# A graph-network layer on one core: more second column tiles, more single rows by SyncE, pair loads by twos, smaller number loads on ScalarE

## The chip, the cores and the metric

The kernel runs on one core of one Trainium2 chip. The metric is the device time of one execution in microseconds. One execution of the kernel before was recorded by the profiler; its rows are read below.

## The reference

212,500 edges (sorted by destination) connect 12,500 nodes of 64 numbers each. Each edge makes a message from its source node, its destination node and 32 edge numbers; the messages are summed by destination, and every node is updated and normalised.

```
msg_in = jnp.concatenate([nodes[row], nodes[col], edge_features], axis=-1)
messages = relu(msg_in @ mW1 + mb1) @ mW2 + mb2
aggregated = jax.ops.segment_sum(messages, col, num_segments=12500)
upd = relu(concatenate([nodes, aggregated]) @ uW1 + ub1) @ uW2 + ub2
return _layernorm(nodes + upd)
```

In the call `row` is `src` and `col` is `dst`. All is float32.

## The kernel before, in words

**Tiles and pairs.** The edges are cut into 208 pairs (`PAIRS`) of 1024 edges, a pair into 8 tiles of 128 edges. A pair needs, per edge, `x[src] @ W_src`, `x[dst] @ W_dst` and `edge @ W_edge`, their sum through a relu, and the sum of the result over edges with equal destination. A first stage writes `x @ W_src` for all nodes to `table_src` in DRAM. Then the engines run through the pairs, fully unrolled, four buffers (`SLOTS`) deep, each engine with a `step` of its own for pair p; they meet only through semaphores.

**Who fetches the source rows.** For the first 6 pairs (`RAW`) GpSimd gathers rows of x itself and TensorE turns and multiplies them. From pair 6 on GpSimd gathers rows of `table_src`, one indirect DMA per tile (L756), 8 per pair at first. From pair 11 (`COL_FROM`) the last tile of a pair is not gathered. Its 128 source rows come in three ways: the first 12 (`COL_ROWS`) as single-row DMAs by SyncE (`load_rows`, L662); the next 60 (`COL_ACT`) as column copies by ScalarE, the last 56 by VectorE in two batches of 28 (`copy_batch`, L512). A column copy takes one 64-number column of the transposed x, which lies in SBUF as `xdeg`, to `col_x`, which TensorE then multiplies by W_src (L884). The column to copy is read at run time: `load_regs` (L494) loads the numbers from a table `col_tab` in SBUF into registers of the engine that issues the copies, 20 at a time on ScalarE (`COL_LOAD`), 28 on VectorE, and one register instruction (L510) makes the addresses of six copies (`COL_GROUP`).

**Second tiles.** In every 16th pair (`TWO_EVERY`), 28, 44, ... 204 (12 pairs, `TWO_PAIRS`), tile 6 is not gathered either (`is_two`), so GpSimd issues 6 gathers instead of 7. Its 128 columns are copied into `two_x` ahead of time, over the 16 pairs before, eight per call of `copy_two` (L449): ScalarE copies columns 0 to 63 in even steps, VectorE columns 64 to 127 in odd steps. TensorE multiplies them (L876), and VectorE's add (`add_gathered`) is split into three for such a pair (L1250, L1252, L1254).

**Order on the engines, in step p.** VectorE: add the gathered rows to the PSUM result of pair p-1 (`hid`, L1254), make the one-hot tiles of pair p (L1220), 28 copies for pair p+1, turn the destination numbers of pair p+1 into a one-hot and its count (`turned`, L1228; it waits for the pair's `dst` load and for TensorE's step p-1), add the sums of pair p-3 (L1279, L1280), 28 copies for pair p+2, in odd steps `copy_two`, and every fourth step a piece of the node update (L1344, L1348). ScalarE: relu of pair p-1 (L1061), its copies for pair p+2, in even steps `copy_two`, the first number load for pair p+3, and the copy of a window `rhs` (L1023), for which TensorE's next step waits. TensorE: sums of pair p-2 (L897, L899), `pre` of pair p+1 (L871, L884), a window (L804). SyncE, in order: the window load (L610), the pair loads of pair p+3 (`load_pair`: edges L590, destinations broadcast to 96 partitions L592), the single rows of pair p+3. GpSimd: the gathers of pair p, as soon as its slot is free, that is when VectorE's add of pair p-4 is done.

The heart of `copy_two`:

```
regs = load_regs(eng, PAIRS + 1 + TWO_PAIRS.index(at), start, TWO_PART)
of = [column(eng, reg, start + j >= COL_ROWS) for j, reg in enumerate(regs)]
for col in of:
    eng.lower_ap(col)
for j, col in enumerate(of):
    ins = copy(two_x[:, at // TWO_EVERY % 2, start + j:start + j + 1], col)
```

The functions that the change touches, and those that call them:

Of the kernel before, what the change touches and what calls it, by code (L numbers as in the profile page):

```python
# [68 lines left out]
PREP = 3  # L69
DFIRST = 6 * SLOTS  # L70
# [18 lines left out]
COL_ROWS = 12  # L89
COL_ACT = 60  # L90
COL_LOAD = 20
COL_DVE = 28
COL_GROUP = 6
DVE_FROM = COL_ROWS + COL_ACT
WORD = 4
COL_MADE = 6
TWO_EVERY = 16
TWO_AT = 12
TWO_FIRST = 28
# [10 lines left out]
assert TWO_FIRST - TWO_EVERY - 1 >= COL_FROM - 2 and TWO_FIRST % TWO_EVERY == TWO_AT and TWO_AT % 2 == 0 and TWO_EVERY * TWO_PART == P  # L110
# [6 lines left out]
def gnn_kernel(nc, x, xT, srcT, dst, dstT, edgeT, mW1, mb1, mW2T, mb2, uW1, ub1, uW2, ub2, out):  # L117
# [4 lines left out]
    with ExitStack() as ctx:  # L122
# [131 lines left out]
        dst_b_in = [sem(f"dst_b_in{i}") for i in range(SLOTS)]  # L254
        edge_in = [sem(f"edge_in{i}") for i in range(SLOTS)]
# [109 lines left out]

        def steps_for_sum(p):


            return 0 if isinstance(p, int) and p < 0 else p + 3
# [62 lines left out]
        def two_start(p):  # L432

            return (TWO_EVERY - 1 - (two_for(p) - 2 - p)) // 2 * TWO_PART

        def two_parts(p):


            return (TWO_PAIRS.index(p) + 1) * (TWO_EVERY // 2)

# [139 lines left out]
        def _(sp):  # L580
# [4 lines left out]
            def load_pair(p, it, k):  # L585

                count = count_of(p)

                after(sp, pe_steps, steps_for_pre(p - SLOTS))
                sp.dma_start(lhs[WIN:P, k, 0:count], edgeT[:, cols(p * PW, count)]).then_inc(edge_in[k], 16)  # L590
                here = dst[cols(p * PW, count)].rearrange("(a n) -> a n", a=1)
                sp.dma_start(dst_t[0:WIN, k, 0:count], here.broadcast_to([WIN, count])).then_inc(dst_b_in[k], 16)  # L592
# [28 lines left out]
            for q, m in TABLE:  # L621
                store_rows(sp, 0, q, m)
                if q == Q_DST:
                    load_dst(0)
                    sp.dma_start(w_dst[0:D, :], mW1[D:2 * D, :]).then_inc(w_dst_in, 16)
                    sp.dma_start(w_dst[D:D + 1, :], mb1).then_inc(w_dst_in, 16)
                if q == Q_PAIRS:
                    sp.wait_ge(starts_ready, 1)
                    for p in range(PREP):
                        load_window(p, 0, p)  # L630
                    for p in range(PREP):
                        load_pair(p, 0, p)
                    load_window(PREP, 0, PREP)
                    sp.dma_start(idx_all[:, FIRST * PT:EARLY * PT], srcT[:, FIRST * PT:EARLY * PT]).then_inc(idx_rest_in, 16)
# [4 lines left out]
            def step(it, k):  # L639
                if isinstance(it, int) and (it, k) == (0, 1):  # L640
                    load_dst(1)
                if (it, k) == (0, 2):
                    sp.dma_start(idx_all[:, EARLY * PT:], srcT[:, EARLY * PT:PAIRS * PT]).then_inc(idx_last_in, 16)
                if pair(it, k, -SLOTS):
                    load_window(*pair(it, k, -SLOTS))
                if pair(it, k, -PREP):
                    load_pair(*pair(it, k, -PREP))
                p = it * SLOTS + k
                if has_rows(p + PREP):
                    load_rows(p + PREP, (k + PREP) % SLOTS)  # L650

            def load_rows(p, k):

                if p == COL_FROM:
                    sp.wait_ge(cols_tabled, 4)
                sp.wait_ge(hsum_made, p - SLOTS + 1)
                if not has_rows(p - SLOTS):
                    sp.wait_ge(gath_zero, p - COL_FROM + 1)
                let(sp)
                for n, reg in enumerate(load_regs(sp, p, 0, COL_ROWS)):  # L660
                    src = sp.snap(reg, donate=True, min_val=0, max_val=N - 1)
                    sp.dma_start(gath[n:n + 1, k, COL_TILE * H:PW], table_src[bass.ds(src, 1), :]).then_inc(rows_in[k], 16)  # L662
# [12 lines left out]
            with sp.Else():  # L675

                for p in range(PREP):
                    sp.wait_ge(edge_in[p], 16)
                    sp.wait_ge(dst_b_in[p], 16)
                    sp.wait_ge(win_in[p], 16)  # L680
                sp.wait_ge(win_in[PREP], 16)
# [32 lines left out]
        def _(pool):  # L714
# [46 lines left out]
            with pool.Else():  # L761
# [3 lines left out]
                for p in range(PREP):  # L765
                    pool.wait_ge(edge_in[p], 16)
                    pool.wait_ge(dst_b_in[p], 16)
# [27 lines left out]
        def _(pe):  # L795
# [57 lines left out]
            def pre(p, it, k):  # L853
# [3 lines left out]
                pe.wait_ge(edge_in[k], it * 16 + 16)  # L857
# [136 lines left out]
        def _(act):  # L994
# [50 lines left out]
            def first_regs(p):  # L1045

                wait_cols(act, p)
                act_regs.append(load_regs(act, p, COL_ROWS, COL_LOAD))
# [21 lines left out]
            def step(it, k):  # L1070
# [9 lines left out]
                if has_cols(p + 2):  # L1080
                    if p + 2 == COL_FROM:
                        first_regs(p + 2)
                    held = act_regs.pop() + load_regs(act, p + 2, COL_ROWS + COL_LOAD, COL_LOAD)
                    copy_batch(act, nc.scalar.copy, to, COL_ROWS, held)
                    for start in range(COL_ROWS + 2 * COL_LOAD, DVE_FROM, COL_LOAD):
                        done = copy_batch(act, nc.scalar.copy, to, start, load_regs(act, p + 2, start, COL_LOAD))
                    done.then_inc(cols_act, 1)
                if p >= TWO_FIRST - TWO_EVERY - 1 and p % 2 == 0 and two_for(p):
# [56 lines left out]
        def _(dve):  # L1145
# [77 lines left out]
            def turned(p, it, k):  # L1223
                count = count_of(p)
                dve.wait_ge(dst_b_in[k], it * 16 + 16)
# [57 lines left out]
            def step(it, k):  # L1283
# [42 lines left out]
                if p >= TWO_FIRST - TWO_EVERY - 1 and p % 2 == 1 and two_for(p):  # L1326
# [114 lines left out]
```

## Time and profile before

| | us |
|---|---|
| median of 3 runs | 1902.04 (1891.63 to 1905.87) |
| the profiled execution | 1905.7 |
| its span, first to last instruction | 1903.9 |
| the column stage as used below | 150 to 1850 of the span |

How to read the rows: PE is TensorE (PEld its weight loads), DVE VectorE, ACT ScalarE, POOL GpSimd, SP SyncE; an engine's name with a q is its sequencer, which loads registers and issues DMAs. An idle time that ended with "issue" is one in which the engine waited for no semaphore that the profile shows: its own sequencer had not handed it the next instruction. "L512" is line 512 of the kernel. Copies are pipelined, so the busy times of single copies overlap: 28 of them stand in 1.78 us.

### The profile page before, as it was taken

How to read it: one execution, taken by the hardware profiler on the slowest of the kernel's cores; microseconds unless marked ns; L12 is line 12 of the kernel's file. 1: busy time of each engine (PE TensorE's matmuls, PEld its weight loads, DVE VectorE, ACT ScalarE, POOL GpSimd, SP SyncE). 2: the span in 40 equal slices, each digit the busy share in tenths (PEclk: the TensorE clock that was granted, in tenths of full speed). 3: DMA queues.
4: the chain of work that ended last, by engine and by line, in shares of the span. 5: the costliest groups of instructions: out<-in, count | busy, mean ns of one | idle time of the engine just before them, and what ended most of it. 6: DMA issues, size and time to landing. Idle time of an engine off the chain costs nothing.

```text
span 1903.9 us, 63311 instructions
## 1 busy us (share of the span) xinstructions
PE 1435.0 (75%) x8842; PEld 1335.1 (70%) x8842; DVE 1581.7 (83%) x13232; ACT 1543.3 (81%) x13345; POOL 1372.0 (72%) x1465
## 2 busy tenths in 40 slices
PE   6777776777777777877777777777777777777888
PEld 6676666766766676766776676766766666777777
DVE  5568888888888888888888888888888888888884
ACT  3258888888888888888888888888888888888884
POOL 7767777777777777777777777777777777777760
PEclk8897788778778878778877887878877878877775
DMA  9744444444444444444444444444444444444430
GB/s 225 193 122 122 125 113 126 114 120 122 115 114 123 116 117 124 114 124 115 121 121 116 122 114 118 120 113 112 125 114 113 118 119 114 126 116 116 124 107 7
DMA packets 123451, 228.54 MB, mean 120 GB/s; under 512 B 50894, under 2 KB 72425, under 8 KB 122575
## 3 DMA queue, kind: packets, MB, share of 16 engines
q1 hardware_dynamic: 68342, 125.25, 22.8%
q0 software_dynamic: 46432, 93.61, 19.7%
q10 hardware_dynamic: 8254, 5.59, 1.2%
q14 instruction: 347, 2.84, 0.5%
q8 instruction: 76, 1.25, 0.3%
HBM read 214.65 MB, written 9.60 MB: 118 GB/s over the span
## 4 chain that ended last, share of the span: by engine, by line
ACT 48%; DVE 16%; issue 11%; PE 8%; ACTq 8%; DVEq 5%; DMA 2%; SPq 1%
ACT col_x L512 39%; DVE col_x L512 9%; ACTq L494 7%; DVEq L494 4%; PE ps_sum L897 3%; ACT hid L1061 3%; DVE lhs L1228 3%; ACT two_x L449 2%; PE ps_pre L871 2%; DVE hid L1254 2%; ACT rhs L1023 1%; DMA table_src<-gath 1%; ACTq L510 1%; ACT sq L1115 1%; DVE xdeg L1280 1%
## 5 line engine op out<-in xcount | busy, mean ns | idle before, releaser
L756 POOL DMA_INDIRECT gath<-table_src,idx_all x1403 | 1324.2, 944 | 465.1 <-issue 417.4
L512 ACT COPY col_x<-xdeg 64x1 f32 x11840 | 1136.9, 187 | 117.1 <-issue 116.5
L897 PE MATMUL ps_sum<-onehot,hid 128*128 128x96 f32 x3322 | 585.3, 350 | 423.8 <-ACT rhs L1023 412.3
L897 PEld LDWEIGHTS ps_sum<-onehot,hid 128*128 128x128 f32 x3322 | 550.1, 259 | 463.4 <-issue 460.9
L512 DVE COPY col_x<-xdeg 64x1 f32 x11044 | 712.0, 136 | 141.4 <-issue 131.5
L871 PE MATMUL ps_pre<-rhs,lhs 128*128 128x128 f32 x3226 | 504.9, 321 | 11.1 <-DVE lhs L1228 8.5
L871 PEld LDWEIGHTS ps_pre<-rhs,lhs 128*128 128x128 f32 x3226 | 484.6, 237 | 14.8 <-DVE lhs L1228 10.2
L1228 DVE TENSOR_SCALAR_CACHE_REDUCE lhs<-lhs,place 96x1024 f32<-96x1024 int32 x208 | 262.9, 1264 | 58.6 <-PE ps_sum L804 35.9
L1254 DVE TENSOR_TENSOR hid<-ps_pre,gath 128x1024 f32<-128x1024 f32 x202 | 242.9, 1202 | 11.3 <-ACTq L1056 5.8
L1061 ACT ACTIVATE hid<-hid 128x1024 f32<-128x1024 f32 x202 | 211.8, 1049 | 11.8 <-DVE hid L1254 4.5
L1220 DVE TENSOR_TENSOR onehot<-ps_iota,dst_rel 128x768 f32<-128x768 f32 (+1 forms) x209 | 196.6, 941 | 0.1
L1023 ACT COPY rhs<-ps_sum 96x128 f32<-96x128 f32 x208 | 54.1, 261 | 127.6 <-issue 85.5
L899 PE MATMUL ps_sum<-ident,deg 96*128 96x96 f32 x416 | 106.4, 348 | 0.0
L804 PE MATMUL ps_sum<-w_dst,xwin 65*96 65x128 f32 x416 | 95.2, 312 | 12.6 <-DMA xwin<-in_xT_dram 12.6
L449 DVE COPY two_x<-xdeg 64x1 f32 x768 | 55.0, 136 | 59.3 <-issue 59.2
L884 PE MATMUL ps_pre<-w_src,col_x 64*128 64x128 f32 x396 | 97.6, 327 | 0.0
L899 PEld LDWEIGHTS ps_sum<-ident,deg 96*128 96x128 f32 x416 | 88.8, 263 | 0.2 <-issue 0.2
L449 ACT COPY two_x<-xdeg 64x1 f32 x768 | 80.2, 187 | 0.7 <-issue 0.5
L884 PEld LDWEIGHTS ps_pre<-w_src,col_x 64*128 64x128 f32 x396 | 59.3, 188 | 25.6 <-issue 3.1
L804 PEld LDWEIGHTS ps_sum<-w_dst,xwin 65*96 65x96 f32 x416 | 51.5, 162 | 36.7 <-DMA xwin<-in_xT_dram 13.0
L1279 DVE TENSOR_TENSOR agg<-agg,ps_sum 128x96 f32 x208 | 50.7, 244 | 12.8 <-PE ps_sum L899 7.3
L1280 DVE TENSOR_TENSOR xdeg<-xdeg,ps_sum 1x96 f32 x208 | 52.6, 253 | 6.4
(120 smaller groups left out, 631.9 us busy)
## 6 DMA issues: line engine op xcount, KB each, us to landing
lhs<-in_dst_dram SPq DMA_DIRECT2D x207, 384.0 KB
gath<-table_src SPq DMA_DIRECT2D x2352, 0.5 KB
lhs<-in_edgeT_dram SPq DMA_DIRECT2D x207, 128.0 KB
gath<-table_src,idx_all POOLq DMA_INDIRECT x1403
table_src<-gath SPq DMA_DIRECT2D x12, 512.0 KB, 8.3
xwin<-in_xT_dram SPq DMA_DIRECT2D x208, 24.0 KB
out_dram<-yout ACTq DMA_DIRECT2D x48, 64.0 KB, 2.1
xdeg<-in_xT_dram ACTq DMA_DIRECT2D x4, 512.0 KB, 11.8
```

What stands on the lines that cost most here:

```text
L449: ins = copy(two_x[:, at // TWO_EVERY % 2, start + j:start + j + 1], col)
L494: eng.load(regs[n:n + 32], col_tab[row:row + 1, half, start + n:start + min(n + 32, count)])
L512: ins = copy(col_x[:, k, start + n + j:start + n + j + 1], col)
L756: pool.indirect_dma_start(gath[0:m, k, j * H:(j + 1) * H], None, table_src, src_by_tile(p, j, m)).then_inc(gathered[k], 16)
L871: mm = nc.tensor.matmul(to[0:m, j * H:(j + 1) * H], lhs[:, k, j * P:j * P + m], rhs[:, k, :], start=True, stop=not by_cols and not two)
L884: mm = nc.tensor.matmul(to[0:m, j * H:(j + 1) * H], of, w_src[0:D, :], start=False, stop=True)
L897: nc.tensor.matmul(bank[:, 0:WIN], hid[0:m, k, j * H:(j + 1) * H], hot(k, j, m), start=(j == 0), stop=(m == TAIL or j == PT - 1))
L899: return nc.tensor.matmul(bank[:, P:P + WIN], deg[0:WIN, k:k + 1].broadcast_to([WIN, P]), ident[0:WIN, 0:WIN], start=True, stop=True)
L1061: nc.scalar.activation(h, h, ACT.Relu).then_inc(hid_made, 1)
L1220: ins = nc.vector.tensor_tensor(to, nums.broadcast_to([m, t, WIN]), at.broadcast_to([m, t, WIN]), ALU.is_equal)
L1228: nc.vector.tensor_scalar(whole, whole.bitcast(I32), place[0:WIN, cols(p, 1)], 0.0, ALU.is_equal, ALU.add, accum_out=deg[0:WIN, k:k + 1]). ...
L1254: nc.vector.tensor_tensor(hid[:, k, at], ps_pre[k % 2][:, at], gath[:, k, at], ALU.add).then_inc(hsum_made, 1)
```

## The change

- Second tiles in every 8th pair: 20, 28, ... 204 (24 pairs). `copy_two` is called in every step on both engines.
- `COL_ROWS` 16 instead of 12, `COL_ACT` 56 instead of 60. SyncE's rows go out in groups of six: the addresses of a group first, then its DMAs.
- ScalarE's 56 numbers are loaded in pieces of 12, 16, 12, 8 and 8, the first of them a step ahead, instead of three times 20.
- `load_pairs` loads the edges and destinations of two pairs by one DMA each, in odd steps, on two semaphores each instead of four. It waits for the later of the two slots.

```diff
-COL_ROWS = 12
-COL_ACT = 60
-COL_LOAD = 20
+COL_ROWS = 16
+COL_ACT = 56
+COL_LOADS = (12, 16, 12, 8, 8)
+ROW_GROUP = 6
-TWO_EVERY = 16
-TWO_AT = 12
-TWO_FIRST = 28
+TWO_EVERY = 8
+TWO_AT = 4
+TWO_FIRST = 20
+        def loads_of(p):
+            return 16 * (p // SLOTS + 1 + (p // 2 == LAST_PAIR // 2))
         def two_start(p):
-            return (TWO_EVERY - 1 - (two_for(p) - 2 - p)) // 2 * TWO_PART
+            return (TWO_EVERY - 1 - (two_for(p) - 2 - p)) * TWO_PART
         def two_parts(p):
-            return (TWO_PAIRS.index(p) + 1) * (TWO_EVERY // 2)
+            return (TWO_PAIRS.index(p) + 1) * TWO_EVERY
...
-            def load_pair(p, it, k):
-                count = count_of(p)
-                after(sp, pe_steps, steps_for_pre(p - SLOTS))
-                sp.dma_start(lhs[WIN:P, k, 0:count], edgeT[:, cols(p * PW, count)]).then_inc(edge_in[k], 16)
-                here = dst[cols(p * PW, count)].rearrange("(a n) -> a n", a=1)
-                sp.dma_start(dst_t[0:WIN, k, 0:count], here.broadcast_to([WIN, count])).then_inc(dst_b_in[k], 16)
+            def load_pairs(p):
+                both = range(p, min(p + 2, PAIRS))
+                after(sp, pe_steps, steps_for_pre(both[-1] - SLOTS))
+                runs = [(q, 1, count_of(q)) for q in both] if LAST_PAIR in both else [(p, 2, PW)]
+                for q, n, count in runs:
+                    k, g = q % SLOTS, p // 2 % 2
+                    from_edges = edgeT[:, cols(q * PW, n * count)].rearrange("c (a n) -> c a n", a=n)
+                    sp.dma_start(lhs[WIN:P, k:k + n, 0:count], from_edges).then_inc(edge_in[g], 16)
+                    here = dst[cols(q * PW, n * count)].rearrange("(b a n) -> b a n", b=1, a=n)
+                    sp.dma_start(dst_t[0:WIN, k:k + n, 0:count], here.broadcast_to([WIN, n, count])).then_inc(dst_b_in[g], 16)
...
-                    for p in range(PREP):
-                        load_pair(p, 0, p)
+                    load_pairs(0)
                     load_window(PREP, 0, PREP)
+                    load_pairs(2)
...
-                if pair(it, k, -PREP):
-                    load_pair(*pair(it, k, -PREP))
+                if k % 2 and pair(it, k, -PREP):
+                    load_pairs(it * SLOTS + k + PREP)
...
-                for n, reg in enumerate(load_regs(sp, p, 0, COL_ROWS)):
-                    src = sp.snap(reg, donate=True, min_val=0, max_val=N - 1)
-                    sp.dma_start(gath[n:n + 1, k, COL_TILE * H:PW], table_src[bass.ds(src, 1), :]).then_inc(rows_in[k], 16)
+                regs = load_regs(sp, p, 0, COL_ROWS)
+                for first in range(0, COL_ROWS, ROW_GROUP):
+                    of = [table_src[bass.ds(sp.snap(reg, donate=True, min_val=0, max_val=N - 1), 1), :] for reg in regs[first:first + ROW_GROUP]]
+                    for row in of:
+                        sp.lower_ap_dma(row)
+                    for n, row in enumerate(of):
+                        sp.dma_start(gath[first + n:first + n + 1, k, COL_TILE * H:PW], row).then_inc(rows_in[k], 16)
...
-                act_regs.append(load_regs(act, p, COL_ROWS, COL_LOAD))
+                act_regs.append(load_regs(act, p, COL_ROWS, COL_LOADS[0]))
...
-                    held = act_regs.pop() + load_regs(act, p + 2, COL_ROWS + COL_LOAD, COL_LOAD)
+                    held = act_regs.pop() + load_regs(act, p + 2, COL_ROWS + COL_LOADS[0], COL_LOADS[1])
                     copy_batch(act, nc.scalar.copy, to, COL_ROWS, held)
-                    for start in range(COL_ROWS + 2 * COL_LOAD, DVE_FROM, COL_LOAD):
-                        done = copy_batch(act, nc.scalar.copy, to, start, load_regs(act, p + 2, start, COL_LOAD))
+                    start = COL_ROWS + len(held)
+                    for count in COL_LOADS[2:]:
+                        done = copy_batch(act, nc.scalar.copy, to, start, load_regs(act, p + 2, start, count))
+                        start += count
...
-                if p >= TWO_FIRST - TWO_EVERY - 1 and p % 2 == 0 and two_for(p):
+                if p >= TWO_FIRST - TWO_EVERY - 1 and two_for(p):
                     copy_two(act, nc.scalar.copy, p, 0, two_act)
...
-                dve.wait_ge(dst_b_in[k], it * 16 + 16)
+                dve.wait_ge(dst_b_in[k // 2], loads_of(p))
...
-                if p >= TWO_FIRST - TWO_EVERY - 1 and p % 2 == 1 and two_for(p):
+                if p >= TWO_FIRST - TWO_EVERY - 1 and two_for(p):
                     copy_two(dve, nc.vector.tensor_copy, p, P // 2, two_dve)
```

## Rows read from the trace of the kernel before

**Rows 1.** The profile page: busy time of each engine, share of the span

```profile
PE 1435.0 (75%) x8842; PEld 1335.1 (70%) x8842; DVE 1581.7 (83%) x13232; ACT 1543.3 (81%) x13345; POOL 1372.0 (72%) x1465
```

**Rows 2.** The page: the chain that ended last, by engine

```profile
ACT 48%; DVE 16%; issue 11%; PE 8%; ACTq 8%; DVEq 5%; DMA 2%; SPq 1%
```

**Rows 3.** Waits, 150 to 1850 us: line, releaser, total us, times, longest us

```profile
PE ps_sum L897 <- ACT rhs L1023: 399.6, 150, 4.7
...
DVE col_x L512 <- issue: 125.6, 299, 0.9
ACT col_x L512 <- issue: 111.3, 340, 0.8
ACT rhs L1023 <- issue: 83.4, 139, 1.2
DVE two_x L449 <- issue: 58.4, 97, 1.0
POOL gath L756 <- DVE hid L1254: 39.1, 68, 1.8
DVE lhs L1228 <- PE ps_sum L804: 22.8, 27, 1.6
```

**Rows 4.** VectorE's groups, 150 to 1850 us: busy, mean ns, idle before

```profile
L1228 DVE TENSOR_SCALAR_CACHE_REDUCE lhs<-lhs,place 96x1024 f32<-96x1024 int32 x192 | 243.1, 1266 | 23.4 <-PE ps_sum L804 22.8 <-issue 0.2
...
L1250 DVE COPY hid<-ps_pre 128x128 f32<-128x128 f32 x11 | 3.2, 291 | 0.3
```

**Rows 5.** The page's costliest groups: GpSimd's gathers

```profile
L756 POOL DMA_INDIRECT gath<-table_src,idx_all x1403 | 1324.2, 944 | 465.1 <-issue 417.4
```

**Rows 6.** ScalarE's timeline: start, us, what, idle before in brackets

```profile
918.58 0.26 ACT L1023 COPY rhs<-ps_sum 96x128 f32<-96x128 f32 x1 [0.72 <-issue]
```

**Rows 7.** Number loads (L494): duration ns min/median/max, first and last start

```profile
L494 ACTq TENSOR_LOAD <-col_tab x688: 545/1279/1491, 121.2 to 1867.4; - x172
L494 DVEq TENSOR_LOAD <-col_tab x491: 595/1897/2174, 122.1 to 1868.4; - x164
L494 SPq TENSOR_LOAD <-col_tab x196: 752/932/962, 117.7 to 1840.0; - x196
```

**Rows 8.** VectorE's timeline, 903 to 936 us

```profile
905.34 0.57 DVE L449 COPY two_x<-xdeg 64x1 f32 x8 [0.42 <-issue]
...
910.07 1.28 DVE L1228 TENSOR_SCALAR_CACHE_REDUCE lhs<-lhs,place 96x1024 f32<-96x1024 int32 x1 [0.36 <-PE ps_sum L804]
...
912.65 1.78 DVE L512 COPY col_x<-xdeg 64x1 f32 x28 [0.84 <-issue]
...
920.96 1.78 DVE L512 COPY col_x<-xdeg 64x1 f32 x28 [0.37 <-issue]
```

**Rows 9.** SyncE's timeline, one step

```profile
908.36 4.83 SPq L662 DMA_DIRECT2D gath<-table_src  x12
...
914.30 0.69 SPq L590 DMA_DIRECT2D lhs<-in_edgeT_dram  x1
915.03 0.42 SPq L592 DMA_DIRECT2D lhs<-in_dst_dram  x1
```

**Rows 10.** SyncE's waits, 150 to 1850 us

```profile
SPq L319 <- DVE hid L1254: 144.8, 157, 2.0
```

**Rows 11.** SyncE's single-row DMAs: duration ns min/median/max

```profile
L662 SPq DMA_DIRECT2D gath<-table_src x2352: 224/228/296, 118.7 to 1845.8; - x196
```

**Rows 12.** SyncE's timeline in the first pairs: destination loads

```profile
69.17 0.46 SPq L592 DMA_DIRECT2D lhs<-in_dst_dram  x1
...
77.40 0.43 SPq L592 DMA_DIRECT2D lhs<-in_dst_dram  x1
...
113.03 0.64 SPq L592 DMA_DIRECT2D lhs<-in_dst_dram  x1
```

**Rows 13.** VectorE's timeline in the first pairs

```profile
78.85 1.27 DVE L1228 TENSOR_SCALAR_CACHE_REDUCE lhs<-lhs,place 96x1024 f32<-96x1024 int32 x1 [4.75 <-DMA lhs<-in_dst_dram]
...
118.13 1.27 DVE L1228 TENSOR_SCALAR_CACHE_REDUCE lhs<-lhs,place 96x1024 f32<-96x1024 int32 x1 [0.78 <-DMA lhs<-in_dst_dram]
```

More of the change, by code:

```diff
@@ L69 @@
 PREP = 3
+assert SLOTS == 4 and PREP == 3 and PAIRS % 4 == 0
 DFIRST = 6 * SLOTS
@@ L88 @@
 COL_TILE = PT - 1
-COL_ROWS = 12
-COL_ACT = 60
-COL_LOAD = 20
+COL_ROWS = 16
+COL_ACT = 56
+COL_LOADS = (12, 16, 12, 8, 8)
 COL_DVE = 28
 COL_GROUP = 6
+ROW_GROUP = 6
 DVE_FROM = COL_ROWS + COL_ACT
+assert sum(COL_LOADS) == COL_ACT and all(n % 4 == 0 for n in COL_LOADS)
 WORD = 4
 COL_MADE = 6
-TWO_EVERY = 16
-TWO_AT = 12
-TWO_FIRST = 28
+TWO_EVERY = 8
+TWO_AT = 4
+TWO_FIRST = 20
 TWO_TILE = COL_TILE - 1
@@ L108 @@
 SUM_ROWS = -(-(N + P) // P) * P
-assert TWO_FIRST - TWO_EVERY - 1 >= COL_FROM - 2 and TWO_FIRST % TWO_EVERY == TWO_AT and TWO_AT % 2 == 0 and TWO_EVERY * TWO_PART == P
+assert TWO_FIRST - TWO_EVERY - 1 >= COL_FROM - 2 and TWO_FIRST % TWO_EVERY == TWO_AT and TWO_AT % 2 == 0 and 2 * TWO_EVERY * TWO_PART == P
 assert RAW + SLOTS < COL_FROM <= EARLY and COL_MADE + 4 < COL_FROM < SLOTS * LAG
@@ L253, in gnn_kernel @@
         raw_pre = sem("raw_pre")
-        dst_b_in = [sem(f"dst_b_in{i}") for i in range(SLOTS)]
-        edge_in = [sem(f"edge_in{i}") for i in range(SLOTS)]
+        dst_b_in = [sem(f"dst_b_in{i}") for i in range(2)]
+        edge_in = [sem(f"edge_in{i}") for i in range(2)]
         win_in = [sem(f"win_in{i}") for i in range(SLOTS)]
@@ L675, in _ @@
             with sp.Else():
-                for p in range(PREP):
-                    sp.wait_ge(edge_in[p], 16)
-                    sp.wait_ge(dst_b_in[p], 16)
+                for g in range(2):
+                    sp.wait_ge(edge_in[g], 16)
+                    sp.wait_ge(dst_b_in[g], 16)
+                for p in range(SLOTS):
                     sp.wait_ge(win_in[p], 16)
-                sp.wait_ge(win_in[PREP], 16)
                 sp.wait_ge(idx_rest_in, 16)
@@ L764, in _ @@
                 pool.wait_ge(lhs_made, 2)
-                for p in range(PREP):
-                    pool.wait_ge(edge_in[p], 16)
-                    pool.wait_ge(dst_b_in[p], 16)
+                for g in range(2):
+                    pool.wait_ge(edge_in[g], 16)
+                    pool.wait_ge(dst_b_in[g], 16)
                 nc.gpsimd.memset(g_less, 1.0).then_inc(memsets, 1)
@@ L856, in pre @@
                 pe.wait_ge(lhs_made, p + 1)
-                pe.wait_ge(edge_in[k], it * 16 + 16)
+                pe.wait_ge(edge_in[k // 2], loads_of(p))
                 pe.wait_ge(rhs_made, p + 1)
```

## The prediction

> **What bounds the kernel now.** I read the page's busy shares first, then the chain, then the waits of the column stage, then the timelines of VectorE, ScalarE and SyncE. The busy shares do not name a bound: VectorE 83%, ScalarE 81%, TensorE 75%, GpSimd 72% [rows 1]. The chain says more: ScalarE with its sequencer holds 56% of the span, VectorE with its own 21%, "issue" 11%, and GpSimd does not appear at all [rows 2]. So the gathers, which the second tiles relieve, do not set the end.
>
> The stage from 150 to 1850 us holds 192 pairs, counted by L1228 [rows 4]: 1700 / 192 = 8.85 us a pair. Against that I set what each engine needs.
>
> GpSimd: (1324.2 + 417.4) / 1403 = 1.24 us a gather, its own issue time included [rows 5]. A pair has 7 gathers less one in sixteen, 6.94 x 1.24 = 8.61 us. The rest are 39.1 us in which it waits for VectorE to free a slot [rows 3], 0.20 us a pair. It is only 2.3% ahead of the others.
>
> ScalarE: TensorE waits 399.6 us for ScalarE's window copy [rows 3]. ScalarE itself stalls 111.3 us ahead of copies and 83.4 us ahead of the window copy with no semaphore to wait for [rows 3], 1.0 us a pair: its sequencer is loading numbers (twenty take 1.28 us [rows 7]) and the engine runs dry, as the 0.72 us of [rows 6] show.
>
> VectorE: the one real wait is 22.8 us for TensorE, 27 times [rows 3], and nothing else [rows 4]. The other idle time is again "issue": 125.6 us ahead of its column copies and 58.4 us ahead of the second tiles' copies [rows 3]. This time belongs to VectorE's own program. So VectorE is as near to its limit as ScalarE, though it is only 83% busy: it has about 0.12 us a pair to spare by its waits.
>
> **The change, part by part.** I start from the profiled execution, 1905.7 us; the median shown is 1902.0, 3.7 less.
>
> *Second tiles, GpSimd.* 24 pairs instead of 12 lose a gather: 12 x 1.24 = 15 us less for GpSimd, which then needs 8.53 us a pair. It is worth nothing while another engine needs more; GpSimd will wait longer for VectorE.
>
> *Second tiles, VectorE.* This is the term that decides. Before, VectorE makes 12 x 8 = 96 calls of eight copies, after, 24 x 8 = 192, one in every step. A call is not eight copies of 64 ns. Its eight numbers are loaded (0.60 us at least [rows 7]) when few copies are left in the queue, and the engine idles first: 58.4 us in 97 gaps [rows 3] is 0.60 us, after which the eight copies take 0.57 us [rows 8]. So a call costs 1.17 us. The bounds: 0.42 + 0.57 = 0.99 us where the idle time was short [rows 8]; 1.0 + 0.57 = 1.57 us if each stalled as long as the longest of these gaps [rows 3]. I take the mean of the stage, 96 x 1.17 = 112 us (95 to 151). VectorE's column copies stay at 28 + 28, so nothing is taken away for it.
>
> The Trainium skill, in "Advanced Engine Details and Errata", section "Engine Queue Depths", gives ScalarE and VectorE a queue of eight instructions. By that, eight copies at 64 ns (28 in 1.78 us) would cover 0.51 of the 0.60 us load, a call would cost about 0.66 us and the 96 calls 63 us. The trace does not agree: the idle time ahead of these copies is 0.42 us in the example and 0.60 us in the mean. I go by the trace.
>
> *What that eats up first.* If VectorE becomes the bound alone, its waits for TensorE go: 22.8 us. Each such wait also starts the next number load late: after the wait of 0.36 us the next 28 copies stand idle 0.84 us, without one 0.37 us [rows 8]. At most 27 x 0.47 = 13 us more; I take 30 us for both (22.8 to 36). This needs ScalarE and TensorE to be early, which the next part gives.
>
> *The split add.* Twelve more pairs add in three pieces. The piece that copies takes 0.29 us [rows 4], the others share the elements that one instruction had: 12 x 0.29 = 3.5 us, 0 to 7.
>
> *ScalarE.* Its copies do not change: 60 + 8/2 = 64 a pair before, 56 + 8 = 64 after. Its loads get shorter: at 1.28/20 = 64 ns a number, 12 numbers take about 0.8 us and 8 take 0.55 us, the smallest load seen [rows 7]. The window copy no longer stands behind a load of 20. I take most of the 1.0 us a pair of stalls as gone; the lower bound is nothing, the upper 195 us. But in the sum it counts zero beyond the 30 us above, because VectorE is late next: 8.85 us a pair is already only 0.12 to 0.19 us above what VectorE needs by itself.
>
> *SyncE, rows and loads by twos.* SyncE waits 144.8 us for VectorE's add [rows 10], 0.75 us a pair, so it works 8.10 of 8.85 us. Four rows more at 4.83/12 = 0.40 us [rows 9] are +1.61 us; four numbers more at 0.93/12 [rows 7] +0.31; half of the pair loads saved, (0.69 + 0.42)/2 [rows 9], -0.55. If grouping the addresses saves nothing, SyncE needs 9.47 us a pair. If it leaves only the DMA itself, 0.228 us a row [rows 11], the 16 rows take 3.65 instead of 6.44 us and SyncE needs 6.7. I take the middle, 8.1, because the groups of six column copies run without a gap inside on both engines that have them. Rows are issued about four pairs ahead of their use, so a SyncE that keeps up delays nobody. Behind a pair load that waits stand the window load and the rows of the same step; in the long stage TensorE's step p-1 is over by then.
>
> *The pair loads in the first pairs.* They wait for the later of two slots, so the destinations of pairs 4, 6 and 8 go out one TensorE step later than before (69.17 becomes about 77.40 [rows 12]). From issue to use it took 9.7 us for pair 4 (69.17 to 78.85) and 5.1 us for pair 9 (113.03 to 118.13) [rows 12, 13], and in each case VectorE stood waiting. For pair 8 nothing covers this, so 5 to 10 us; for the two earlier ones TensorE's raw pairs cover most of it, 0 to 3 us each. Against it the first two pairs' loads are fewer, and the fourth window load goes ahead of the second load. I take +8 us, -2 to +15. In the long stage the loads go out two steps ahead and are covered.
>
> *Sum.* 112 - 30 + 3.5 + 8 = +93.5 us. On 1905.7 that is 1999.2 for the profiled execution, and 3.7 less, **1995.5 us**, against the median. VectorE then needs 8.85 + (112 - 30 + 3.5)/192 = 9.30 us a pair, more than GpSimd's 8.53 and ScalarE's some 8. The forecast's own range: from 95 - 36 - 2 = +57 to 151 - 23 + 7 + 15 = +150; the high end needs every call at its worst, so I put it at +125: 1959 to 2027.
>
> **Rivals.**
>
> *GpSimd sets the pace and the kernel is faster.* The mechanism: ScalarE's stalls were all that held the pairs back, and VectorE's calls fit into time that it has. Then GpSimd's 39.1 us of waits go, and its 15 us of gathers: 1902 - 54 = 1848 us. For it: ScalarE has most of the chain [rows 2], and GpSimd is 2.3% behind. Against it: VectorE can take in only 30 us, 0.31 us a call, and the eight copies alone stand 0.57 us. It decides from a call price under 0.3 us. Chance 0.06.
>
> *The copies ahead hide a call's load.* With the load wholly under the 28 copies before it, a call costs its copies' 0.57 us [rows 8]: 55 - 30 + 3.5 + 8 = +36, 1938 us. For it: some of each load is hidden already (0.42 us idle [rows 8] against 0.60 us [rows 7]). Against it: the mean idle time is no smaller than the smallest load. Chance 0.11. (By the page's queue of eight it would be 63 in place of 55, 1947 us.)
>
> *Nothing to measure.* VectorE's other stalls shrink by as much as the calls add, some 0.45 us a pair, because loads of the other engines stand beside them less. Some 1902 us. For it: ScalarE's loads are shorter. Against it: ScalarE's and VectorE's loads take the same 64 to 68 ns a number, alone or not. Chance 0.05.
>
> *SyncE becomes the bound.* Grouping saves nothing, 9.47 us a pair: 0.17 x 192 = 33 us above the forecast, 2028 us; VectorE's add would wait for single rows. For it: 16 rows are 6.4 us of work at the old price. Against it: two of the three instructions of a row are address work that the groups take ahead. Chance 0.08.
>
> **How the numbers follow.** The forecast has 0.70, the rivals 0.06, 0.11, 0.05 and 0.08. The range takes in the forecast's own, SyncE's case and that of the hidden loads: 1938 to 2032; out of it are GpSimd's pace, no change, and the ends of the others. About 1% (19 us) is what a measurement of this kernel tells from no change; within it lies the third rival alone. Faster 0.06, same 0.05, slower 0.89.
>
> **What would show it right or wrong.** Right: L449 on VectorE with 1536 copies and about 110 us idle before it, all "issue"; VectorE's waits for TensorE near zero; VectorE with more of the chain and ScalarE with less; ScalarE's "issue" stalls well under 100 us, with waits for VectorE's add in their place; GpSimd's waits for VectorE's add several times 39 us; some 9.3 us a pair. SyncE would still wait for VectorE's add. Wrong: idle time per call of VectorE under 0.3 us, a pair under 8.7 us, or VectorE's add waiting for rows, which is SyncE's case. If the stage keeps its pace and the time is lost before 150 us, the pair loads were mis-sized.

## The result, and the profile after

The changed kernel takes 2013.27 us (median of 10 runs, 2011.2 to 2029.21) against 1902.25 us (10 runs) for the kernel before: ratio 1.060, 95% interval 1.057 to 1.063, so 111 us slower. The forecast was 1995.5 us, with a range of 1938 to 2032. The direction and VectorE as the new bound are as forecast; the time is 17.8 us higher. The kernel before has two groups of times, two of its ten at 1891.7 us and eight at 1901.8 to 1905.9, and its profiled execution is of the upper group. The profiled execution has a span of 2009.1 us against 1903.9: +105.2 us, which is what the traces have to explain.

In the page after, lines have moved (L449 is L457, L512 is L520, L494 is L502, L1228 is L1245, L1254 is L1271, L756 is L771, L1023 is L1038, L804 is L819, L871 is L886, L897 is L912, L1061 is L1076, L662 is L677). First its busy times and the chain that ended last, against [rows 1, 2]:

```profile
PE 1583.1 (79%) x8866; PEld 1448.2 (72%) x8866; DVE 1638.9 (82%) x14028; ACT 1569.6 (78%) x13325; POOL 1363.7 (68%) x1453
...
DVE 61%; DVEq 18%; issue 12%; PE 4%; DMA 2%; ACT 1%; SPq 1%; ACTq 0%
```

TensorE's share rose by four points, VectorE's fell by one, and yet VectorE with its sequencer (DVEq) went from 21% of the chain to 79%. ScalarE went from 56% to 1%. Busy shares could not have told this.

The waits of the stage from 150 to 1950 us, which answer to [rows 3] (line, releaser, total us, times, longest):

```profile
PE ps_pre L886 <- DVE lhs L1245: 263.5, 140, 3.8
POOL gath L771 <- DVE hid L1271: 184.8, 140, 2.3
DVE col_x L520 <- issue: 136.0, 313, 1.5
DVE two_x L457 <- issue: 117.1, 196, 1.0
...
PE ps_sum L912 <- ACT rhs L1038: 94.7, 79, 3.1
ACT hid L1076 <- DVE hid L1271: 71.6, 80, 2.1
ACT two_x L457 <- issue: 64.8, 191, 0.8
ACT rhs L1038 <- issue: 64.3, 152, 0.8
```

TensorE, GpSimd and ScalarE all wait for VectorE now: TensorE for 263.5 us (6.6 before), GpSimd for 184.8 us (39.1 before), ScalarE for 71.6 us. TensorE's wait for ScalarE's window copy fell from 399.6 to 94.7 us. VectorE's groups in the same stretch, against [rows 4]:

```profile
L1245 DVE TENSOR_SCALAR_CACHE_REDUCE lhs<-lhs,place 96x1024 f32<-96x1024 int32 x191 | 241.3, 1263 | 0.8
...
L457 DVE COPY two_x<-xdeg 64x1 f32 x1528 | 109.6, 136 | 117.8 <-issue 117.1
```

The wait for TensorE ahead of the destinations' instruction (22.8 us) is gone; VectorE waits for no engine at all. What idle time it has is ahead of copies, and it doubled ahead of the second tiles', from 58.4 to 117.1 us.

To cut the span into parts, the first and the last column copy of VectorE are a good pair of marks. They stand in the view of one line: durations min/median/max, first and last start. Before:

```profile
L512 DVE COPY col_x<-xdeg x11044: 130/135/149, 124.1 to 1870.3; 64x1 f32 x198
```

and after:

```profile
L520 DVE COPY col_x<-xdeg x11048: 130/135/148, 137.8 to 1988.2; 64x1 f32 x198
```

- Until the first column copy: 137.8 - 124.1 = +13.7 us.
- From the first to the last, the column stage: 1850.4 against 1746.2 us, +104.2. Over 197 pairs that is 9.39 against 8.86 us a pair.
- From the last column copy to the end: 20.9 against 33.6 us, -12.7.

Together +105.2 us. The same three numbers for every kernel that was run, from the same row of each trace, and the median times with their ratio to runs of the kernel before that were made beside them (medians 1902.25 to 1903.84 us):

| kernel | first copy | stage | us a pair | end | time, us | ratio (95%) |
|---|---|---|---|---|---|---|
| before | 124.1 | 1746.2 | 8.86 | 33.6 | 1902.25 | |
| after | 137.8 | 1850.4 | 9.39 | 20.9 | 2013.27 | 1.060 (1.057 to 1.063) |
| A: after, pair loads single | 121.3 | 1850.3 | 9.39 | 21.6 | 1994.9 | 1.051 (1.046 to 1.056) |
| B: after, second tiles every 16th | 135.0 | 1724.6 | 8.75 | 20.3 | 1891.8 | 0.995 (0.992 to 0.998) |
| C: before, second tiles every 8th | 123.2 | 1861.7 | 9.45 | 25.1 | 2016.2 | 1.061 (1.057 to 1.064) |
| D: after, second tiles by ScalarE alone | 138.8 | 1887.9 | 9.58 | 32.7 | 2055.06 | 1.079 (1.075 to 1.083) |
| E: after, VectorE's calls of 16 | 138.6 | 1816.3 | 9.22 | 20.7 | 1978.23 | 1.040 (1.037 to 1.044) |
| F: before, ScalarE's pieces | 122.9 | 1715.0 | 8.71 | 22.4 | 1861.57 | 0.978 (0.975 to 0.982) |
| G: F with calls of 16 | 124.2 | 1694.8 | 8.60 | 21.9 | 1842.67 | 0.970 (0.965 to 0.974) |
| H: after, no loads in VectorE's calls | 139.1 | 1723.4 | 8.75 | 21.2 | 1888.84 | 0.996 (0.993 to 0.999) |
| I: after, table rows side by side | 135.6 | 1804.4 | 9.16 | 22.5 | 1967.13 | 1.034 (1.032 to 1.037) |
| K: G, table rows side by side | 122.5 | 1698.0 | 8.62 | 22.4 | 1844.7 | 0.969 (0.967 to 0.972) |

### The profile page after: what moved, and what is told of

It is laid out like the page before. It is cut to its first block, busy times and chain, and to the rows that moved or that the text cites. A ratio compares the mean times of both kernels' runs of the same rounds, so it can differ in the third digit from the quotient of the medians.

```text
span 2009.1 us, 65330 instructions
## 1 busy us (share of the span) xinstructions
PE 1583.1 (79%) x8866; PEld 1448.2 (72%) x8866; DVE 1638.9 (82%) x14028; ACT 1569.6 (78%) x13325; POOL 1363.7 (68%) x1453
## 4 chain that ended last, share of the span: by engine, by line
DVE 61%; DVEq 18%; issue 12%; PE 4%; DMA 2%; ACT 1%; SPq 1%; ACTq 0%
DVE col_x L520 33%; DVEq L502 14%; DVE lhs L1245 9%; DVE two_x L457 5%; DVE hid L1271 5%; DVE onehot L1237 4%; DVE xdeg L1297 2%; DVEq L518 2%; DVE agg L1296 2%; DVEq L455 1%; DMA table_src<-gath 1%; PE ps_sum L912 1%; PE ps_pre L886 1%; DMA xwin<-in_xT_dram 1%; SPq L585 0%
## 5 line engine op out<-in xcount | busy, mean ns | idle before, releaser
L771 POOL DMA_INDIRECT gath<-table_src,idx_all x1391 | 1315.8, 946 | 591.7 <-issue 388.8
L520 ACT COPY col_x<-xdeg 64x1 f32 x11052 | 1066.7, 187 | 37.5 <-issue 14.5
L886 PE MATMUL ps_pre<-rhs,lhs 128*128 128x128 f32 x3226 | 617.2, 367 | 280.4 <-DVE lhs L1245 277.3
L520 DVE COPY col_x<-xdeg 64x1 f32 x11048 | 712.9, 135 | 153.1 <-issue 142.1
L886 PEld LDWEIGHTS ps_pre<-rhs,lhs 128*128 128x128 f32 x3226 | 568.1, 272 | 314.5 <-DVE lhs L1245 307.9
L912 PE MATMUL ps_sum<-onehot,hid 128*128 128x96 f32 x3322 | 546.1, 334 | 105.2 <-ACT rhs L1038 100.2
L912 PEld LDWEIGHTS ps_sum<-onehot,hid 128*128 128x128 f32 x3322 | 526.4, 247 | 129.2 <-issue 122.3
L1245 DVE TENSOR_SCALAR_CACHE_REDUCE lhs<-lhs,place 96x1024 f32<-96x1024 int32 x208 | 262.3, 1261 | 48.0 <-DMA lhs<-in_dst_dram 45.8
L1076 ACT ACTIVATE hid<-hid 128x1024 f32<-128x1024 f32 x202 | 212.0, 1050 | 81.2 <-DVE hid L1271 79.4
L1271 DVE TENSOR_TENSOR hid<-ps_pre,gath 128x1024 f32<-128x1024 f32 x202 | 239.6, 1186 | 11.4 <-ACTq L1071 5.8
L457 ACT COPY two_x<-xdeg 64x1 f32 x1536 | 161.6, 187 | 65.1 <-issue 64.9
L457 DVE COPY two_x<-xdeg 64x1 f32 x1536 | 110.2, 136 | 118.3 <-issue 117.7
L1038 ACT COPY rhs<-ps_sum 96x128 f32<-96x128 f32 x208 | 54.3, 262 | 100.1 <-issue 66.4
L819 PE MATMUL ps_sum<-w_dst,xwin 65*96 65x128 f32 x416 | 111.9, 358 | 18.1 <-DMA xwin<-in_xT_dram 18.1
L899 PE MATMUL ps_pre<-w_src,col_x 64*128 64x128 f32 x396 | 119.8, 391 | 0.0
L819 PEld LDWEIGHTS ps_sum<-w_dst,xwin 65*96 65x96 f32 x416 | 60.8, 192 | 49.8 <-DMA xwin<-in_xT_dram 18.7
L1127 ACT ACTIVATE upd<-ps_node,ub1c 128x256 f32<-128x256 f32 x47 | 22.3, 475 | 62.9 <-PE ps_node L958 62.9
```

The source lines that it names most:

```text
L520: ins = copy(col_x[:, k, start + n + j:start + n + j + 1], col)
L771: pool.indirect_dma_start(gath[0:m, k, j * H:(j + 1) * H], None, table_src, src_by_tile(p, j, m)).then_inc(gathered[k], 16)
L886: mm = nc.tensor.matmul(to[0:m, j * H:(j + 1) * H], lhs[:, k, j * P:j * P + m], rhs[:, k, :], start=True, stop=not by_cols and not two)
L899: mm = nc.tensor.matmul(to[0:m, j * H:(j + 1) * H], of, w_src[0:D, :], start=False, stop=True)
L912: nc.tensor.matmul(bank[:, 0:WIN], hid[0:m, k, j * H:(j + 1) * H], hot(k, j, m), start=(j == 0), stop=(m == TAIL or j == PT - 1))
L1076: nc.scalar.activation(h, h, ACT.Relu).then_inc(hid_made, 1)
```

## The experiments

The theory: VectorE's 96 more calls for second tiles set the new pace; ScalarE's shorter loads are worth some 30 us that the calls take back; loads by twos cost some time in the first pairs. Against it stand the rivals of the prediction: that the 16 rows hold SyncE and by it all, or that ScalarE still does.

**A. The pair loads single again**, at their old place and on their old semaphores, in the changed kernel.

```diff
-                    load_pairs(0)
+                    for p in range(PREP):
+                        load_pair(p, 0, p)
                     load_window(PREP, 0, PREP)
-                    load_pairs(2)
...
-                if k % 2 and pair(it, k, -PREP):
-                    load_pairs(it * SLOTS + k + PREP)
+                if pair(it, k, -PREP):
+                    load_pair(*pair(it, k, -PREP))
...
```

> The changed kernel with the pair loads one by one again, all else as changed. Theory: the loads by twos cost only in the first pairs (VectorE's first column copies come at 137.9 us of the span instead of 124.1), the stage's pace of 9.40 us a pair is VectorE's own. Then the time falls by about 14 us, to 1999, and the pace stays. Rival (SyncE sets the pace): half a microsecond more of SyncE's work a pair shows at once, some +95 us, 2100. Rival (the first pairs' delay is taken up later): no change, 2013.

It came out 18 us faster than the changed kernel. The stage did not move (1850.3 us); the first column copy came 16.5 us earlier. In the changed kernel VectorE's waits from 0 to 150 us show why:

```profile
DVE lhs L1245 <- DMA lhs<-in_dst_dram: 45.8, 4, 14.8
```

and in the kernel before:

```profile
DVE lhs L1228 <- DMA lhs<-in_dst_dram: 22.1, 6, 9.4
```

Four waits for destinations, the longest 14.8 us, against six before; in A they are 12.5 us in two. In the kernel before and in A the same instruction also waits for TensorE, 11.7 and 19.4 us, which it does not in the changed kernel; together it waits 45.8 us there, 33.8 before and 31.9 in A. So loading by twos costs 16.5 us, all of it ahead of the stage.

**B. Second tiles in every 16th pair again**, all else as changed (VectorE's calls in odd steps, ScalarE's in even ones).

```diff
-TWO_EVERY = 8
-TWO_AT = 4
-TWO_FIRST = 20
+TWO_EVERY = 16
+TWO_AT = 12
+TWO_FIRST = 28
...
```

> The changed kernel with second tiles in every 16th pair again (96 calls of eight copies on VectorE instead of 192); rows, number pieces and pair loads as changed. Theory (VectorE's calls): 112 us of calls go, VectorE comes down to what it needed before without its waits, about 8.70 us a pair, 1886 us with the 14 us of the first pairs. Rival (SyncE's sixteen rows set the pace): stays near 2013. Rival (ScalarE's stalls alone held the kernel before): GpSimd's pace, 1870 or less.

The time of 1891.8 us is near what was expected, but the chain shows something that was not:

```profile
SPq 45%; DVE 24%; issue 16%; DVEq 7%; PE 4%; DMA 2%; ACT 1%; ACTq 0%
```

SyncE's queue holds 45%, and its waits from 150 to 1800 us, which were 144.8 us before [rows 10] and are 143 us in the changed kernel, shrink to this:

```profile
SPq L618 <- PE ps_sum L819: 1.5, 3, 0.7
...
```

SyncE waits 2.1 us in all, next to nothing, so 8.75 us a pair is what 16 rows cost it. Had the second tiles been free, the kernel would have stopped there, hardly below the 8.86 us of before.

**C. Second tiles in every 8th pair alone**, in the kernel before: the edit of B turned round, with 12 rows, loads of 20 and single pair loads.

> The kernel before with second tiles in every 8th pair as the only edit (12 rows, 60 copies and pieces of 20 on ScalarE, single pair loads). Theory (VectorE's calls): 1902 + 112 - about 20 + 3.5, some 1997 us. Rival (SyncE's rows do the harm): GpSimd's 15 us saved or nothing, 1887 to 1902. Rival (ScalarE sets the pace, now with 68 copies at 93 ns and its old stalls): 0.37 us a pair more, 1972.

2016.2 us: the second tiles alone bring the whole loss. The chain (ScalarE 44%, VectorE 21%, the two sequencers 7% each) shows that here ScalarE, with its 68 copies and its loads of 20, is at its limit along with VectorE: TensorE waits 391.3 us for the window copy from 150 to 1800 us. So C by itself does not separate the two, and its time is 19 us above what was expected. For the changed kernel E and H separate them, because they touch VectorE's copies alone.

**D. All second-tile copies on ScalarE**, none on VectorE, in the changed kernel.

```diff
                     copy_two(act, nc.scalar.copy, p, 0, two_act)
+                    copy_two(act, nc.scalar.copy, p, P // 2, two_act)
...
-                    copy_two(dve, nc.vector.tensor_copy, p, P // 2, two_dve)
```

> The changed kernel with all copies of the second tiles on ScalarE (16 a step there, none on VectorE). Theory (VectorE's calls): VectorE falls to some 8.1 us a pair, and the next bounds are GpSimd 8.53, ScalarE some 8.4 with 72 copies, SyncE 8.65: about 8.70 us a pair, 1880 us. Rival (SyncE's rows or the pair loads set the pace): near 2013. Rival (ScalarE is at its limit as well): 0.74 us of copies more a pair than it has, above 2013.

2055.06 us, where the theory expected 1880: a clear miss. The chain:

```profile
ACT 66%; ACTq 13%; issue 9%; PE 7%; DMA 2%; DVE 1%; SPq 1%; DVEq 1%
```

ScalarE takes over, 9.58 us a pair, and VectorE now waits 250.1 us in 117 waits for TensorE, which waits for ScalarE. The prediction had ScalarE at "some 8" us a pair, the expectation at 8.4 with eight copies more. In the changed kernel it waits for others 71.6 us for VectorE's add, 58.4 us at the node update and 20.0 us at the window copy: 150 / 191 = 0.79 us a pair, so it needs 9.39 - 0.79 = 8.6 us. There was never room on it for eight copies more. D shows ScalarE's limit, and so says nothing against VectorE's.

**E. VectorE's second-tile copies in calls of 16**, in odd steps only: the same copies and numbers, half as many calls.

```diff
-                    copy_two(dve, nc.vector.tensor_copy, p, P // 2, two_dve)
+                if p % 2 == 1 and two_for(p):
+                    copy_two(dve, nc.vector.tensor_copy, p, P // 2, two_dve, 2 * TWO_PART)
...
```

> The changed kernel with VectorE's second-tile copies in half as many calls: 16 numbers and 16 copies in odd steps, none in even steps; the number of copies is the same. Theory (a call costs its numbers' load, beyond what the copies queued before it cover, and its copies): 16 numbers take about 1.1 us, some 0.2 are covered, so a call of 16 idles 0.9 to 1.0 us and copies 1.07 us, 96 x 2.0 against 192 x 1.17: 20 to 35 us less, 1980 to 1993. Rival (a fixed price for each call): half of 225 us goes, some 1900. Rival (the copies alone): no change, 2013.

35 us faster than the changed kernel, from VectorE's side alone. Half as many calls also mean half as many changes between the table's rows, which I takes up; how the 35 us divide was not tried.

**F. ScalarE's pieces alone**, in the kernel before (12, 16, 12, 12 and 8, since it has 60 numbers there).

```diff
-COL_LOAD = 20
+COL_LOADS = (12, 16, 12, 12, 8)
...
```

> The kernel before with ScalarE's 60 numbers loaded in pieces of 12, 16, 12, 12 and 8 as the only edit. Theory: ScalarE's stalls of about 1 us a pair go, VectorE's waits for TensorE go with them, and VectorE's own program is next at some 8.70 us a pair: 30 us less, 1873. Rival (ScalarE's stalls alone held the kernel): GpSimd's pace, 39 us less or more, 1863 and below. Rival (the stalls were idle time that costs nothing): 1902.

1861.57 us: with this part of the change alone the kernel before is 2.2% faster (1.8 to 2.5). The chain passes to VectorE:

```profile
DVE 60%; DVEq 18%; issue 10%; PE 5%; ACT 4%; DMA 2%; ACTq 1%; SPq 1%
```

The stage shrinks by 31.2 us (1.6% of the kernel's time), to 8.71 us a pair. In the profiled executions another 11 us are at the end of the kernel (below), and nothing shows that the pieces have a part in these.

**G. F with VectorE's copies in 48 calls of 16** instead of 96 of eight.

```diff
-                if p % 2 == 1 and two_for(p):
+                if p % 4 == 1 and two_for(p):
-                    copy_two(dve, nc.vector.tensor_copy, p, P // 2, two_dve)
+                    copy_two(dve, nc.vector.tensor_copy, p, P // 2, two_dve, 2 * TWO_PART)
...
```

> As the run with pieces alone, and VectorE's second-tile copies in 48 calls of 16 instead of 96 of eight. Theory: VectorE's program gets shorter by some 0.05 to 0.1 us a pair, and GpSimd (8.61 us a pair) is close behind: 10 to 18 us less than with pieces alone, 1855 to 1865. Rival (GpSimd or ScalarE already sets the pace there): no difference from pieces alone.

1842.67 us, 3.0% faster than the kernel before: the fastest that was found, with K beside it.

**H. No number loads in VectorE's calls**, in the changed kernel: its second-tile copies take fixed columns. The second half of the second tiles is then of other nodes.

```diff
-                    copy_two(dve, nc.vector.tensor_copy, p, P // 2, two_dve)
+                    at, start = two_for(p), P // 2 + two_start(p)
+                    for j in range(start, start + TWO_PART):
+                        ins = nc.vector.tensor_copy(two_x[:, at // TWO_EVERY % 2, j:j + 1], xdeg[0:D, j:j + 1])
+                    ins.then_inc(two_dve, 1)
```

> The changed kernel in which VectorE's second-tile copies take fixed columns, so that they need no numbers loaded; copies, counts and waits stay (the second tiles' second half is then of other nodes). Theory (half of a call is the load): 0.6 us a step goes, 192 x 0.6 = 115 us, unless SyncE at some 8.7 us a pair stops it earlier: 1885 to 1900. Rival (the copies are what costs): no more than 20 us less, 1993 or above.

124 us faster than the changed kernel, with the same 1536 copies (107.3 us busy, no idle time ahead of them). Fixed columns also need none of the register instructions that make the addresses (L455), so loads and addresses go together here. Together they cost more than the copies do; and 124 us is likely a lower bound, because the stage stops at 8.75 us a pair as in B, with ScalarE 35% and SyncE's queue 25% of the chain, VectorE 5%, and SyncE's waits at 2.2 us from 150 to 1800 us.

**I. Other rows of the table, nothing else**, in the changed kernel. The numbers of all tiles lie in one table in SBUF, one partition a tile: the pairs' rows first, the second tiles' behind them, in partitions 92 to 115. The length of one load depends on the stretch. From 700 to 1000 us (number loads, ns min/median/max):

```profile
L502 DVEq TENSOR_LOAD <-col_tab x99: 594/1859/2162, 700.3 to 999.9; - x99
```

and from 1250 to 1550 us:

```profile
L502 DVEq TENSOR_LOAD <-col_tab x95: 816/1897/2370, 1248.7 to 1549.2; - x95
```

The shortest are the loads of eight numbers: 0.60 us in the one stretch, 0.82 us in the other. In the second the pairs' rows lie in partitions under 64 and the second tiles' above, and VectorE's loads go to and fro between them. In I each second tile's row stands behind the eight pairs in whose steps it is loaded, and the table is filled in that order.

```diff
+TAB_STEP = TWO_EVERY + 1
+ROW_AT = [p + p // TWO_EVERY for p in range(PAIRS)] + [TWO_EVERY] + [at // TWO_EVERY * TAB_STEP + TWO_EVERY for at in TWO_PAIRS]
...
-            row, half = p % TAB, p // TAB
+            at = ROW_AT[p]
+            row, half = at % TAB, at // TAB
...
```

> The changed kernel, only the order of the rows in the table of numbers is changed: a second tile's row stands right behind the rows of the eight pairs in whose steps it is loaded, so that both lie in the same half of the partitions (0 to 63 or 64 to 127) nearly always; copies, loads, waits and queues are the same. In the trace of the changed kernel a load takes 0.82 us for eight numbers, against 0.60 us, where the load before it was of a row in the other half, and 28 numbers 2.1 us against 1.9; that is so in some 115 of 192 steps, twice in a step (the call of eight, and the 28 behind it). Theory, that such a change of half costs VectorE 0.215 us each time and stands on its path: 115 x 2 x 0.215 = 49 us at most, some of it under copies that are still queued: 25 to 49 us less than the changed kernel, some 1975 us, with VectorE still the bound. Rival, that the longer loads have another reason (which engines load at that time, how far the table reaches): within 8 us of the changed kernel, 2013 us, and loads of 0.82 us as before.

1967.13 us, 46 us faster than the changed kernel, by the place of a few rows in a table. From 1250 to 1550 us the shortest load is back:

```profile
L506 DVEq TENSOR_LOAD <-col_tab x99: 598/1858/2162, 1248.3 to 1549.1; - x99
```

Summed over the trace's records, VectorE's 587 number loads take 874.1 us instead of 915.3: 41.2 us less, and the stage is 46.0 us shorter. ScalarE's loads shrink as well, from 887.8 to 849.6 us, but VectorE and its sequencer still have 81% of the chain in I and ScalarE 1%. The idle time ahead of VectorE's copies from 150 to 1800 us, which is 125.5 and 108.9 us over 175 pairs in the changed kernel, is in I, over 180 pairs:

```profile
DVE col_x L524 <- issue: 113.9, 270, 1.6
...
DVE two_x L460 <- issue: 90.3, 183, 0.9
```

**K. The same order of rows in G.**

> The kernel before with ScalarE's pieces and VectorE's 48 calls of sixteen, and the same order of table rows as in the run above (second tiles in every sixteenth pair, 12 rows by SyncE, single pair loads). Theory, that this kernel is paced by GpSimd's gathers, which wait for VectorE for only 6 us in the stage: 0 to 8 us less than the 1842.7 us without the new order. Rival, that VectorE's loads still set its pace: 29 calls x 2 x 0.215 = 12 us less, some 1830 us.

1844.7 us, as G. The chain names what bounds K:

```profile
POOL 59%; issue 21%; DVE 8%; PE 4%; DMA 2%; DVEq 2%; ACT 1%; SPq 1%; ACTq 0%; POOLq 0%
```

The chain of G still has VectorE at 66% with 15% for its sequencer, but there too GpSimd waits for VectorE no more than 6.1 us from 150 to 1800 us (K: 2.7), and VectorE's shorter loads win nothing. With VectorE relieved the gathers are the bound at last, at 8.60 to 8.62 us a pair; the prediction had worked out 8.61 for them [rows 5].

## Why the prediction was right, and where it was off

**VectorE as the bound: right, and for the reason given.** Its waits for TensorE are gone, its idle time is all "issue", it has 79% of the chain, and TensorE waits for it 263.5, GpSimd 184.8 us. B, E, H and I each make VectorE's calls fewer, larger, free of loads or shorter to load, and win 121, 35, 124 and 46 us.

**The price of a call: too low, by what stands behind it.** This is the term that was mis-sized, "96 x 1.17 = 112 us". By F, VectorE with no other limit needs 8.71 us a pair (the prediction: 8.85 - 30/192 = 8.69). The changed kernel takes 9.39, 0.69 us more; over 197 pairs that is 135 us, less the 3.5 us of split adds, and over 96 calls it is 1.37 us a call.

The 1.17 us were the engine's idle time ahead of the call's copies plus the copies, and that much a call did cost. Summed over the traces' records, the idle time ahead of VectorE's copies is, in us:

| ahead of | before | F | after | I |
|---|---|---|---|---|
| the second tiles' eight copies | 58.8 | 58.8 | 116.6 | 95.4 |
| the 28 column copies that come next (for pair p+1) | 38.5 | 40.6 | 53.9 | 38.4 |
| the other 28 (for pair p+2) | 93.2 | 86.6 | 88.4 | 87.1 |

From F to the changed kernel the first row grows by 57.8 us, and 96 x 0.57 = 55 us of copies come to it: 112.5 us, as forecast. What the prediction left out is the second row, +13.3 us: the load of numbers that follows a call. With the third row (+1.8) and the split adds this makes some 131 of the 135 us. Against the kernel before, the prediction had the idle time ahead of the column copies fall by up to 13 us; it rose by 10.6.

The reason is the place of the table's rows. In 115 of the 192 calls (58 of 96 before) the row of the second tile lies in the other half of the partitions (0 to 63, 64 to 127) from the pairs' rows. There the load of eight takes 0.83 us and the engine idles 0.70 us ahead of the eight copies; in the other 77 calls it is 0.60 and 0.47 us. The mean of 0.60 us that the prediction took is a mixture of the two. The load of 28 behind the call shows it again: 2.14 us, with 0.20 us idle behind it, against 1.89 and 0.05 us (steps without a load of L1281 between them). With the rows side by side (I), with as many calls, the second row is back at 38.4 us.

There is another way to count. The loads took 837.2 us before (491 of them, summed over the trace's records) and 915.3 after (587), +78.1 us; with 55 us of copies that is 133 us. That a load costs VectorE its whole duration, and not the idle time that follows it, would give nearly the same number as the table does, and no run separates the two.

What the copies ahead hide of a load can be read from the records too. When the load of eight starts, five copies of the 28 have mostly still to start, and they cover 0.39 us of it in the mean of the calls with a load of 0.60 us. Behind the load stand the register instructions for the addresses (L455), and 0.26 us pass from its end to the first copy: 0.60 - 0.39 + 0.26 = 0.47 us. The prediction took the load less the idle time, 0.18 us, as what was hidden and left out the address work. The Trainium skill, "Advanced Engine Details and Errata", section "Engine Queue Depths", gives ScalarE and VectorE eight instructions. By that figure 0.51 us would be covered, an estimate from eight copies at 64 ns; the 0.39 us of this trace are nearer to it than the prediction thought, and no run here shows how many instructions the queue can hold.

**"I take 30 us for both": right in its size.** F gives 31.2 us of the stage. The waits for TensorE went as said (22.8 us); the idle time ahead of the column copies fell by 4.5 us in F, not by up to 13, and where the last 4 us come from is open. All of it is eaten up by the calls.

**The split adds**: their copying piece takes what was said, 0.29 us (23 of them in the stage, 6.7 us with those of before).

**ScalarE: right that it is no longer the bound, wrong in its pace.** "Some 8" us a pair are 8.6 (D). Its stalls did not go either: [rows 3] have 111.3 and 83.4 us, after there are 12.5, 64.3 and, newly ahead of the second tiles' copies, 64.8 us, 142 in all where "well under 100" was expected. That the pieces help is shown by F: from 150 to 1800 us ScalarE's stalls ahead of the column copies fall from 107.3 to 16.5 us, those ahead of the window copy from 80.7 to 62.1, and TensorE waits for that copy 198.4 us instead of 391.5.

**SyncE: the middle was too low.** The prediction took 8.1 between 6.7 and 9.47 us a pair; B and H show 8.75. A timeline of SyncE after, against [rows 9]:

```profile
906.72 6.14 SPq L677 DMA_DIRECT2D gath<-table_src  x16
...
916.98 5.55 SPq L677 DMA_DIRECT2D gath<-table_src  x16
```

A row takes 0.35 to 0.38 us instead of 0.40; the groups saved little. It did not touch the time, because VectorE is slower still, and so SyncE's rival was rightly not the likeliest. But it takes the ground from the rival with GpSimd's pace: its 8.53 us a pair could not have been reached with 16 rows. The range's upper end of 2032 us is 4 us above SyncE's case, the highest that was worked out; the measured time needs neither.

**The pair loads in the first pairs: "+8 us, -2 to +15"**, by A 16.5 us, above that range; the first column copy is 13.7 us later than before because other parts of the change give back 2.8. The prediction counted one late pair in full and let TensorE's raw pairs cover most of the rest; the changed kernel waits for four loads.

**The end of the kernel** was not in the sum, and here the forecast had luck. It is 12.7 us shorter after: the profiled execution of before runs it at 0.52 of the full clock (PE, PEld, DVE, ACT and POOL busy with counts, then PEclk, DMA share, GB/s):

```profile
1870.00:1903.00 33.00, 28.29 (x116) 25.75 (x116) 7.75 (x30) 8.50 (x39) 0.00 (x0) 0.52 0.04 10
```

and the one after does not:

```profile
1988.00:2009.00 21.00, 15.59 (x109) 14.38 (x108) 7.57 (x29) 5.83 (x22) 0.00 (x0) 0.83 0.05 15
```

A granted clock of 0.52 is nearly all at 1.2 GHz, 0.83 mostly at 2.4, and TensorE is busy 28.3 against 15.6 us for about as many matmuls. In the 25 us ahead of these stretches TensorE was busy 21.8 us at 0.75 before and 20.0 us at 0.79 after, much the same. Of the twelve traces only before and D have the lower level there (0.51 and 0.50 behind the last column copy), and their ends are the long ones, 33.6 and 32.7 us; the other ten have 0.80 to 0.84 and 20.3 to 25.1 us. Why one execution falls to the lower level there was not tried. The executions without a trace do not show which level they had. In the sum it hides part of the loss: without it the forecast of the profiled execution, 93.5 us, stands against 117.9 and not 105.2.

So: terms of 112, -30, 3.5 and 8 were predicted, 93.5 us; in the traces they are some 132, -31.2, 3.5 and 13.7, and -12.7 at the end, 105.3 us. The calls and the pair loads were put 20 and 6 us too low, and the end gave 13 us back.

## What to carry to other kernels

Where an engine's own program is the bound, price an added piece of work by all that it puts into that program: its loads, its address instructions, its copies, and what it does to the load that comes next. Here the idle time ahead of the piece and its copies gave 112 us, and with the idle time behind it 128. A small edit that takes work from the bound (F, I, or G's larger calls) can beat a large one that moves work to it: of this change one part alone took 31 us (1.6%) out of the stage, and with the rest the kernel is 6% slower. Before giving an engine more, work out the need of every engine from its own waits: by these runs GpSimd (8.61), VectorE (8.71) and ScalarE (8.86) lay within 3% of each other in the kernel before.

## What was not expected of the hardware

- A load of numbers into registers from SBUF is longer when the load before it, on the same engine, was of a partition in the other half (0 to 63, 64 to 127): eight numbers on VectorE 0.82 instead of 0.60 us, 28 numbers some 2.1 instead of 1.9. Every fourth step shows it without any second tile: behind a load from partition 0 (L1281, and its like in the kernel before) the 28 numbers of a pair whose row lies under 64 take 1.90 us, of one from 64 on 2.10, in both kernels. Putting the rows side by side took 41.2 us of loads and 46 us of time away (I). What in the chip does it was not tried; that it is the row's place and not the time or the other engines is what I shows.
- Taking addresses in groups ahead of the DMAs saved 0.02 to 0.05 us of 0.40 a row on SyncE, in the steps shown.
- Where GpSimd was the bound it kept 8.60 to 8.62 us a pair (G, K), the 1.24 us a gather that [rows 5] give while it still waited for others.
